# A ViT tower on one core: fifteen filler products of a tile of ones left out of TensorE's program

## What was changed

Three calls of `keep_busy`, of six, three and six products, go out, and with them a wait of TensorE that stood ahead of the first. The other calls, all before the end of attention, stay.

```diff
             h2_transposes(0)
             h2_transposes(1)
-            pe.wait_ge(dve_f, 36)
-            keep_busy(6, 7)
             h2_transposes(2)
             h2_transposes(3)
-            keep_busy(3, 7)
...
             for t in range(2, TILES):
                 rows_down(last, t)
-            keep_busy(6, 1)
             for t in range(TILES):
                 add_results(t)
```

## What the kernel has to compute

```
h = _L0_tok_ref(x, ...)              # 16 images of 36 patches: layernorm, 768 -> 256, layernorm, position table
h = _layernorm(h + _L0_attn_ref(h))  # differential attention, 8 heads
h = _layernorm(h + _L0_ffn_ref(h))   # the feed-forward below

router = xf @ Wg                                    # 576 tokens, 8 experts
top_logits, idx = jax.lax.top_k(router, 2)
probs = jax.nn.softmax(top_logits)
w = zeros.at[arange(n)[:, None], idx].add(probs)
h = silu(einsum('tc,ech->eth', xf, W1)) * einsum('tc,ech->eth', xf, W2)
y = einsum('eth,ehc,te->tc', h, W3, w)              # 8 experts, hidden 352
y = y + (silu(xf @ Ws1) * (xf @ Ws2)) @ Ws3         # shared expert, hidden 704
```

## The kernel as it stood

| | before |
|---|---|
| median of 3 runs | 311.34 us (310.24 to 314.55) |
| profiled execution: time / span | 311.3 us / 309.5 us |
| mean granted TensorE clock | 0.993 |
| TensorE (PE) busy | 296.4 us, 96% |
| weight loads (PEld) busy | 284.4 us, 92% |
| VectorE (DVE) busy | 218.4 us, 71% |
| ScalarE (ACT) busy | 170.8 us, 55% |
| GpSimd (POOL) busy | 154.9 us, 50% |
| chain that ended last: PE / DVE / DMA | 83% / 9% / 2% |

### Its profile

The page is one execution under the profiler, slowest core; times in us unless marked ns, Lnnn a source line. Parts: engine busy times, 40 slices in busy tenths (PEclk is TensorE's granted clock), DMA queues, the critical chain, the costliest instruction groups (busy, mean ns, idle before and its releaser), DMA issues.

```text
span 309.5 us, 6490 instructions
## 1 busy us (share of the span) xinstructions
PE 296.4 (96%) x2241; PEld 284.4 (92%) x2241; DVE 218.4 (71%) x528; ACT 170.8 (55%) x383; POOL 154.9 (50%) x163
## 2 busy tenths in 40 slices
PE   6798999999999999999999999999999999999993
PEld 6788988999999999999999999898999999999982
DVE  2888587757676577775777768678868888888225
ACT  2762546646656565556655563555547788663300
POOL 2273334776756856578568365316702444443214
PEclk9999999999999999999999999979999999999999
DMA  6941599161060420703208200012431222221052
GB/s 228 300 155 52 130 285 332 41 219 63 29 254 2 163 118 0 280 0 112 101 2 285 107 0 3 0 53 102 153 91 33 70 75 77 71 70 37 34 168 79
DMA packets 17800, 33.85 MB, mean 109 GB/s; under 512 B 2764, under 2 KB 11532, under 8 KB 16748
## 3 DMA queue, kind: packets, MB, share of 16 engines
q1 hardware_dynamic: 16572, 30.21, 30.4%
q0 software_dynamic: 1200, 3.28, 3.0%
HBM read 26.91 MB, written 6.57 MB: 108 GB/s over the span
## 4 chain that ended last, share of the span: by engine, by line
PE 83%; DVE 9%; DMA 2%; POOL 2%; ACT 1%; issue 1%; SPq 1%; POOLq 0%; DVEq 0%
PE ps L424 19%; PE ps L426 17%; PE ps L425 17%; PE ps L862 7%; PE ps L555 6%; PE ps L526 5%; PE ps L578 3%; DMA region<-in_x 2%; PE ps L851 2%; PE ps L434 1%; PE ps L815 1%; PE ps L540 1%; DVE bns L1312 1%; POOL rstd L1878 1%; DVE split_region L1322 1%
## 5 line engine op out<-in xcount | busy, mean ns | idle before, releaser
L2009 POOL DMA_INDIRECT result_scratch<-yrow,slot x16 | 23.6, 1474 | 47.4 <-DVE yrow L1807 44.9
L424 PE MATMUL ps<-hT,qks 128*128 128x288 f32 x128 | 39.3, 307 | 0.0
L425 PE MATMUL ps<-hT,qks 128*128 128x288 f32 x128 | 37.7, 295 | 0.0
L426 PE MATMUL ps<-hT,qks 128*128 128x288 f32 x128 | 37.7, 294 | 0.0
L968 ACT ACTIVATE oT<-ps,cst 128x288 fp32r<-128x288 f32 x32 | 16.0, 501 | 39.1 <-PE ps L426 39.1
L968 ACT ACTIVATE qkT<-ps 128x288 f32<-128x288 f32 x64 | 25.9, 411 | 19.0 <-PE ps L426 19.0
L1919 POOL TENSOR_TENSOR sqs<-sq 128x288 f32<-128x288 f32 x15 | 12.1, 810 | 36.9 <-ACT sq L1040 36.9
L1759 DVE TENSOR_TENSOR weu<-we,weu 128x704 fp32r<-128x704 f32 x32 | 27.2, 882 | 0.0
L1911 POOL TENSOR_TENSOR prob<-prob,rsum 108x648 f32<-108x648 f32 x15 | 19.0, 1270 | 14.3 <-DVE rsum L1419 14.2
L424 PE MATMUL ps<-weu,xcol 128*128 128x352 f32 x64 | 24.9, 388 | 0.0
L424 PE MATMUL ps<-os,oT 128*128 128x256 f32 (+1 forms) x80 | 24.4, 305 | 0.0
(11 more groups left out here) (217 smaller groups left out, 936.4 us busy)
## 6 DMA issues: line engine op xcount, KB each, us to landing
we<-in_wexp SPq DMA_DIRECT2D x8, 1088.0 KB, 5.6
qk_raw<-in_wqk SPq DMA_DIRECT2D x8, 512.0 KB, 8.2
slot_scratch<-zero SPq DMA_DIRECT2D x1, 2064.0 KB, 11.5
xrow<-slot_scratch SPq DMA_DIRECT2D x16, 129.0 KB, 2.1
v_raw<-in_wv SPq DMA_DIRECT2D x8, 256.0 KB, 2.7
o_raw<-in_wo SPq DMA_DIRECT2D x8, 256.0 KB, 3.3
region<-in_x SPq DMA_DIRECT2D x4, 384.0 KB, 6.8
r<-in_w SPq DMA_DIRECT2D x5, 256.0 KB, 3.7
```

Of the source, the lines that this page charges most:

```text
L424: nc.tensor.matmul(o, lhs[0], rhs[0], start=first, stop=False)
L425: nc.tensor.matmul(o, lhs[0], rhs[1], start=False, stop=False)
L426: return nc.tensor.matmul(o, lhs[1], rhs[0], start=False, stop=last)
L2009: G.indirect_dma_start(ys_dram, bass.IndirectOffsetOnAxis(slot[:, j:j + 1], 0), yrow[:, j % 3, :], None, bounds_check=2 * TOK + SLOTS - 1) ...
```

## Expected

TensorE was taken to bound the kernel from the end of attention to the loaded results. Before 311.3 us, minus 0.3 us for the fillers, plus 1.3 us for the clock, gave about 312.3 us, range 310.0 to 315.0.

## Timing with the edit

New time over old: 1.0096, so slower.

| | before | after |
|---|---|---|
| median of 7 runs | 311.34 us (310.24 to 314.55) | 314.68 us (313.02 to 316.86) |
| ratio, 95% interval | | 1.0096 (1.0061 to 1.0131) |
| profiled execution: time / span | 311.3 / 309.5 us | 313.83 / 312.0 us |
| mean granted clock | 0.993 | 0.981 |
| TensorE busy | 296.4 us | 297.1 us |

The account below looks back on a forecast made before the run.

Parts of the forecast that it names:

- stand in waiting time: Behind attention, the first six fillers run while TensorE would stand still anyway; leaving out the nine wins at most 0.1 us.
- 0.1 us from the nine: Between attention and the shared expert's first product, leaving out the nine fillers wins at most 0.1 us.
- 0.2 us from the last six: Near the end, ahead of the loaded results, leaving out six fillers of 1.42 us was counted as winning 0.2 us.
- the clock's term: Behind attention, a longer half speed costs up to 3 us, weighed at a half or less: plus 1.3 us on average.
- half speed lasts longer: Behind attention, half speed from about 199 to 206 us costs up to 3 us more; chance a half or less.
- the prediction's own 3 us: Behind attention, the most that some 3 us more work at half speed, from about 199 to 206 us, would cost.
- the half speed would only move: Behind attention, half speed comes earlier but is no longer, so it costs the same again.
- the way to the other side: Half speed falls wholly on the routing stretch, over by 202 us; dense products run at full speed: about 310.5 us.

## Looking back

### Why the prediction was right in sign and too small in size

The prediction said 312.3 us, 1.0 us more than before, in a range of 310.0 to 315.0 us. Measured were 314.68 us, 3.3 us more than before and near the upper end of the range.

**The fillers were taken to stand in waiting time, and they did.** Of the fifteen, nine stand behind attention (six between the transposes, three ahead of the first product of the shared expert) and six near the end. From the first transposes behind attention to the first product of the shared expert it took 3.81 us with the nine fillers and 3.80 us without them: without the fillers TensorE stands still 1.73 us more there (the prediction said some 2 us), and the first product comes when VectorE has given up its block. With the six ahead of the loaded results left out alone the kernel took 310.69 us, against 310.66 us for the kernel before beside it (ratio 0.9991, 0.9973 to 1.0009). The prediction expected 0.3 us less from both together, 0.1 us from the nine and 0.2 us from the last six; 0.01 us of the first is in the traces, and the second is too small for the runs to show.

**The clock was named as what decides, and it did.** The main cause of the loss is that TensorE ran at half speed for 10.2 us behind attention (197.7 to 208.0 us) where it had been 3.4 us (202.6 to 206.0 us). In that stretch products start 0.24 us apart instead of 0.14 us. From the first product of the shared expert to the ranking of the experts it took 10.57 us instead of 7.86 us, 2.7 us more: the 2.5 us by which the span grew and the 0.25 us by which the traced execution was ahead when attention ended. With only the nine fillers behind attention left out the kernel took 313.48 us against 310.66 us, ratio 1.0094, as with the whole change (1.0096), with half speed again for 10.2 us. And the time goes with the length of the half speed: the same work, from the first product to the ranking, took 6.32 us in an execution without any, 7.86 us with 3.4 us of it, 10.57 us with 9.4 us and 10.96 us with 10.2 us, which is 0.45 us for each microsecond at half speed.

**The step that failed is the weight of the clock's term.** The prediction put the chance that half speed lasts longer at a half or less and counted 1.3 us on average; the trace shows 2.7 us. All seven executions after the change had a mean clock of 0.978 to 0.987, while the 28 of the kernel before that were run later, beside the experiments, had 0.990 to 0.998, and the seven with the nine fillers alone left out, run there too, 0.975 to 0.987: the two sides do not overlap. (One of the seven executions of the kernel before that the change was measured against took 314.55 us; its clock is not on record.) So the longer half speed belonged in the sum for every execution and not for a half of them. With the prediction's own 3 us for it, the sum 311.3 - 0.3 + 3 would have been 314.0 us; 314.68 us was measured. That the half speed would only move did not come true, and the way to the other side, over before the dense products, did not either: it lasted until 208.0 us.

**That the 3 us came near the measured 2.7 us is partly luck.** The prediction let half speed run from about 199 to 206 us, so that it ended where it had ended before, and priced that at up to 3 us. But 7 us are only 3.6 us more than before, and at 0.45 us each they would cost 1.6 us. In the trace half speed ended at 208.0 us, although TensorE had by then been busy without a gap from 199 us on. Counted from the first product, TensorE worked at half speed for 207.96 - 198.57 = 9.4 us, 6.0 us more than before, and at 0.45 us each that is the 2.7 us. So the stretch was taken too short for the price put on it.

The Trainium skill, "TensorE: Matmul & The Clock Gate", section Terms, counts the penalty as the time at the low clock times the share of the clock that is lost. By that rule the 10.2 - 3.4 = 6.8 us would be an estimate of 3.4 us; the trace has 2.7 us and so stays below it; the first 0.85 us at half speed, 197.72 to 198.57 us, lie ahead of the first product, where TensorE ends its transposes and then waits 0.39 us for VectorE.

**What stays open.** With the six fillers between the transposes left out alone, the kernel lost nothing that the runs can tell (ratio 1.0013, 0.9983 to 1.0042), though TensorE stood still for the same 1.83 us. With the three ahead of the first product left out alone it lost about half (1.0055, 1.0021 to 1.0089), in executions that differ by 4.2 us and whose mean clock runs from 0.981 to 0.993. Only with all nine left out did every execution stay at 0.987 or below. How long half speed lasts still differs among those: as an estimate, an execution at 0.987 had (0.987 - 0.982) x 312 / 0.5 = 3.1 us less of it than the traced one at 0.982, which had 10.2 us. Why the clock stays low through 9 us of uninterrupted products and loads, and why the fillers prevent it, was not found out.

### What to carry to other kernels

Useless work in a waiting time may not be free to leave out: here it cost nothing where it stood, and its worth lay in the granted clock of the microseconds behind it. Before such work goes, look for a stretch behind it that already runs at half speed, price a longer one whole (here 2.7 us) rather than by a share, and take the price of a microsecond at half speed from rows of the same work at both levels (here 0.45 us). And look at the mean clock of every execution beside its time: with the three fillers ahead of the first product left out alone, the traced execution was the fastest of ten and showed no loss (310.5 us), while the median was 312.36 us.

### What was not expected of the hardware

With all fifteen fillers out, the clock fell to half at 197.7 us, behind a stand-still of 1.83 us but while TensorE was working again, and it came back only at 208.0 us, 9 us into uninterrupted work. With only the six fillers between the transposes out, the same 1.83 us brought no such fall in the traced execution. Behind attention, the stretches at half speed came in two lengths in the five traces that had one there: 3.4 us in three (the kernel before, those six out alone, the three ahead of the first product out alone) and 10.2 us in two (all fifteen out, the nine behind attention out); in the sixth, with only the last six out, that place ran at full speed throughout.
